# Two adapter layers on one core: another order of the setup's work on four engines, and of GpSimd's work for the combined weights

## The chip, the cores and the metric

The kernel runs on one core of a Trainium2 chip. The metric is the device time of one execution in microseconds (us). Before the change the median of three executions is 511.24 us (511.02 to 511.52). All data is float32; the comparison is with a float32 reference.

## The reference

`x` has 64 sequences of 64 tokens and 1024 features, so 4096 rows. Two layers are applied, each added to its input.

```python
# layer 0: an adapter chosen per sequence, rank 16
Bx  = jnp.einsum('bni,bri->bnr', x, B[adapter_ids])
x   = x + jnp.einsum('bnr,bor->bno', Bx, A[adapter_ids])
# layer 1: a dense product and a gated sum of 8 experts of rank 16
base   = jnp.einsum('btd,od->bto', x, W)
logits = jnp.einsum('btd,ed->bte', x, Wr) + bias_of_language        # 5.0 on one expert
topw, topi = jax.lax.top_k(logits, 2)
gates  = scatter of softmax(topw) to topi
h      = jnp.einsum('btd,erd->bter', x, A1)
x   = x + base + 2.0 * jnp.einsum('bter,bte,eor->bto', h, gates, B1)
```

## The kernel before, in words

**Tiles.** The 4096 rows are 32 tiles of 128 rows (two sequences each). Tiles 0 to 7 (K = 8) are handled one by one; tiles 8 to 31 are handled as 12 pairs. A float32 operand of a product is split into a high part (`_hi`, a rounded fp32r) and a low part (`_lo`, what is left), and TensorE (PE) multiplies hi by hi, hi by lo and lo by hi.

**Weights.** The columns [A1, Wr, W + identity] are turned in 18 units of 128x512: `turn_unit(u)` on PE (unit u is half `u % 2` of block `u // 2`), `w_hi_part(u)` on ScalarE (ACT), and the low part either on VectorE (DVE, `w_lo_part`) or, for units 1, 4, 5 and 8, as `subtract_hi(u)` on PE and `w_lo_part` on ACT. Units share PSUM banks, so a unit waits until the low part of the one before it in the bank is done (`UNIT_BANK_HAD`).

**One tile m.** `load_a(m)` and `load_b(m)` gather the adapter's rows by two indirect DMAs and one, issued from GpSimd's (POOL's) queue. `bT_part` and `aT_part` turn them on DVE; `a_raw` is a single buffer, so aT(m) waits for a_lo(m-1). `make_bx(m)` (PE), then a chain of small DVE and ACT steps (for tile 0 `bx_own_part`, `sum_bx`, `bx_part`; later `swap_part`, `bx_half_part`, `pair_part`, `bx_rest`) gives `bx_t`. ACT's `a_hi_part(m)` and POOL's `a_lo_part(m)` (DVE's for tiles 0 and 2) split a. `add_l0(m)` (PE) adds the first layer's product, and ACT and DVE split the sum (`x1_hi_part`, `x1_lo_part`). `make_part(n, 0..2)` (`first_part` in tile 0) are the products with the weights in three column parts. After part 0 DVE computes the gates in eleven small steps (`choose_experts`, `weigh_experts`, with ACT's `exp_part` between), the last of which writes `gated`; PE's `turn_gated(n)` stands between parts 1 and 2, waits for it and turns it, and `add_lora` ends the tile. ACT copies results out.

**Pairs.** For a pair of tiles q the columns 128 to 1023 of the product are made by a scheme of seven block products instead of eight. It needs combined weight blocks, T1 to T4: `t_chunk(c)`, seven dependent 128x448 tensor_tensors on POOL, makes T1, T2 and T4 of chunk c of four; `t3_chunk(c)` makes T3 (chunks 0 and 1 on DVE, 2 and 3 on POOL, three operations each); ACT's `t2_split` and `t3_split` make the high parts, and POOL's `t_low(k, c)` (k = 1 for T2, k = 2 for T3) the low parts. T1 is split at the first pair (`t1_hi` on ACT, `t1_low` on POOL), T4 by ACT and DVE at tile 7. Sums of x blocks S1 to S4 are split by ACT (`s1_hi` ...) and POOL (`s_lo`); `product(...)` makes a block product.

**Order.** Each engine runs a list of steps that is written out by hand, in program order; semaphores are the only link between engines. A step that waits holds back all steps behind it on its engine. POOL's list: gathers and a_lo for tile m, with the work on T between them. In particular POOL waits for `gated` of tile 7 (`pool.wait_ge(gate_step, GATE * K)`, line 566) before a_lo(9), and the first pair has two `t1_low` before the gather for tile 11 and two behind `a_lo(10)`. SyncE's queue (x loads, stores) has no step that the change touches.

Of the kernel before, what the change touches and what calls it, by code (L numbers as in the profile page):

```python
# [5 lines left out]
F32 = mybir.dt.float32  # L6
# [3 lines left out]
ALU = mybir.AluOpType  # L10
# [9 lines left out]
def two_adapter_layers(nc, x, adapter_ids, lang_ids, l0_A, l0_B, l1_W, l1_Wr, l1_A, l1_B, out):  # L20
# [43 lines left out]
    with ExitStack() as ctx:  # L64
# [345 lines left out]
        def _(pool):  # L410
# [13 lines left out]
            def reload_b(m):  # L424
                pool.wait_ge(bT_ready, m - 1)
                load_b(m)
# [105 lines left out]

            pool.wait_ge(w_lo_dve, len(LO_DVE))
            pool.wait_ge(w_lo_act, len(LO_ACT))
            t_chunk(0)
            pool.wait_ge(t_step, 7)
            for m in range(3, 3 + CB):
                a_lo_part(m, m + 1, max(m, 4))
                pool.wait_ge(a_lo_ready, m + 1)
                reload_b(m + 2)  # L540
                if m > 3:
                    reload_a(m + 1)
                if m - 2 < CB:
                    t_chunk(m - 2)
                    pool.wait_ge(t_step, 7 * (m - 1))
                else:
                    for c in range(T3_DVE, CB):
                        t3_chunk(c)
                    pool.wait_ge(t3_pool, 3 * (CB - T3_DVE))
                if m != 4:  # L550
                    t_low(*{3: (1, 0), 5: (1, 1), 6: (2, 0)}[m])
                    pool.wait_ge(t_lo, {3: 1, 5: 2, 6: 3}[m])
            a_lo_part(K - 1, K, K - 1)
# [3 lines left out]
            reload_a(K + 1)  # L557
            for c in range(2, CB):
                t_low(1, c)
            for c in range(1, CB):  # L560
                t_low(2, c)
            pool.wait_ge(t_lo, 2 * CB)
            a_lo_part(K, K + 1, K + 1)
            pool.wait_ge(a_lo_ready, K + 1)
            reload_b(K + 2)
            pool.wait_ge(gate_step, GATE * K)
            a_lo_part(K + 1, K + 2, K + 1)
            pool.wait_ge(a_lo_ready, K + 2)
            reload_b(K + 3)
            reload_a(K + 2)  # L570

            def s_lo(q, which, slot, raw):
                pool.wait_ge(ss_hi, 4 * q + which)
                nc.gpsimd.tensor_tensor(xs[:, slot, 1, :, :], raw, xs[:, slot, 0, :, :].bitcast(F32),  # L574
                                        ALU.subtract).then_inc(ss_lo, 1)

            def t1_low(c):
                pool.wait_ge(f_hi, CB + c + 1)
                nc.gpsimd.tensor_tensor(t_w[:, 0, 1, c, :], t_raw[:, 0, 1, c, :],  # L579
                                        t_w[:, 0, 0, c, :].bitcast(F32), ALU.subtract).then_inc(f_lo, 1)  # L580

# [12 lines left out]
            for q in range(PAIRS):  # L594
# [3 lines left out]
                s_lo(q, S2, s2_slot(q), xt[:, 1, chunks(1), :])  # L598
                if q == 0:
                    t1_low(0)  # L600
                    t1_low(1)
                    pool.wait_ge(f_lo, 2)
                if more:
                    reload_a(b + 2)
                pool.wait_ge(gate_step, GATE * (a + 1))
                s_lo(q, S1, s1_slot(q), xt[:, 1, chunks(0), :])
                s_lo(q, S4, s4_slot(q), s4[:, :, :])
                if more:
                    pool.wait_ge(ss_lo, 4 * q + S4)
                    a_lo_paired(a + 2, b + 2, b + 2)  # L610
                    if q == 0:
                        t1_low(2)
                        t1_low(3)
                        pool.wait_ge(f_lo, CB)
                    if b + 4 < T:
                        reload_b(a + 4)
                        reload_b(b + 4)
                    pool.wait_ge(bx_step, bx_count(b + 2))
                    a_lo_paired(b + 2, min(b + 4, T - 1), b + 2)
                    if b + 4 < T:  # L620
                        reload_a(a + 4)

        @block.tensor
        def _(pe):
# [201 lines left out]
            make_bx(0)  # L826
            sum_bx(0)
            subtract_hi(4)
            subtract_hi(5)
            turn_unit(8)  # L830
            subtract_hi(8)
            turn_unit(9)
            turn_unit(10)
            turn_unit(11)
            add_l0(0)
            first_part(0, HH, 0)
            first_part(0, HH, 1)
# [104 lines left out]
        def _(act):  # L942
# [212 lines left out]
            w_hi_part(6)  # L1155
            w_hi_part(7)
            w_hi_part(8)
            w_lo_part(4)
            a_hi_part(0)
            w_lo_part(5)  # L1160
            w_lo_part(8)
            w_hi_part(9)
            w_hi_part(10)
            x1_hi_part(0)
            w_hi_part(11)
# [16 lines left out]
            for n in range(1, K):  # L1182
# [9 lines left out]
                if n + 1 < K:  # L1192
                    x1_hi_part(n + 1)
                if 2 <= n < 2 + CB:
                    t2_split(n - 2)
                if n in (3, 5):
# [3 lines left out]
                if n == K - 2:  # L1200
                    for c in range(T3_DVE, CB):
                        t3_split(c)
                    put_part(K)
                if n == K - 1:
                    split_a(K)
                    put_part(K + 1)
                    for c in range(CB):
                        t_last_split(c)
# [43 lines left out]
        def _(dve):  # L1252
# [303 lines left out]
            wr_lo_part()  # L1556
            bT_part(0)
            bx_own_part(0)
            bx_part(0)
            aT_part(0)  # L1560
            w_lo_part(6)
            w_lo_part(7)
            a_lo_part(0)
            bT_part(1)
# [114 lines left out]
```

## Time and profile before

| | us |
|---|---|
| median of three executions | 511.24 |
| profiled execution, whole | 511.52 |
| its span, first to last instruction | 509.7 |
| PE busy in it | 498.9 |
| DVE, ACT, POOL busy | 388.2, 278.7, 285.9 |

Busy times are from the page. "Idle before" in a timeline row, in brackets, is how long the engine had done nothing, and behind the arrow stands what ended the wait. PEld is PE's loading of the stationary operand. DMA-issuing rows of POOL are its indirect gathers. Mean granted TensorE clock over the span: 0.992 of the full 2.4 GHz. The setup takes up to about 45 us, tiles 1 to 7 are finished at about 156 us, and the pairs follow, 29.3 us each.

### The profile page before, as it was taken

Reading aid. Unit: us, or ns where it says so; the run is one execution under the profiler, and the core shown is the slowest. Engines: PE = TensorE matmul, PEld = TensorE weight load, DVE = VectorE, ACT = ScalarE, POOL = GpSimd, SP = SyncE. Lnnn points to the kernel's source line nnn. Section 1 sums busy time; section 2 is a strip of 40 time slices with the busy share of each in tenths; the row PEclk is TensorE's granted clock in tenths of the full one; section 3 lists DMA queues with packets and bytes.
Section 4 is the critical chain, followed back from the end, with each engine's and each line's share of the span. In section 5 each row is a group of like instructions: output and inputs, shape, how many; then the busy total and the mean of one; then the engine's idle time right before and its main releaser. Section 6 shows DMA issues by size and latency. Waiting matters only on the chain.

```text
span 509.7 us, 9820 instructions
## 1 busy us (share of the span) xinstructions
PE 498.9 (98%) x3356; PEld 461.3 (91%) x3356; DVE 388.2 (76%) x914; ACT 278.7 (55%) x617; POOL 285.9 (56%) x253
## 2 busy tenths in 40 slices
PE   7799999999999999999999999999999999999997
PEld 6688999899989899999999999999999999999996
DVE  5679779698767969687886969778786978788622
ACT  4555443623557474756646485655647465664721
POOL 5441896898846847365455637445463745544320
PEclk9899999999999999999999999999999999999999
DMA  8933334423532443334343433344353334331201
GB/s 333 327 102 109 95 94 134 115 79 76 177 95 93 136 135 93 96 125 104 131 139 125 117 96 116 96 148 114 125 144 114 94 85 146 105 125 41 85 24 60
DMA packets 31158, 60.45 MB, mean 119 GB/s; under 512 B 4348, under 2 KB 20476, under 8 KB 31108
## 3 DMA queue, kind: packets, MB, share of 16 engines
q1 hardware_dynamic: 24432, 38.81, 24.2%
q0 software_dynamic: 6656, 20.98, 14.1%
q8 instruction: 27, 0.44, 0.4%
q14 instruction: 23, 0.19, 0.1%
q10 hardware_dynamic: 20, 0.03, 0.0%
HBM read 43.02 MB, written 16.78 MB: 117 GB/s over the span
## 4 chain that ended last, share of the span: by engine, by line
PE 92%; DVE 2%; POOL 2%; DMA 1%; ACT 1%; issue 1%; POOLq 0%; ACTq 0%; DVEq 0%
PE x_bank L793 23%; PE o_bank L747 17%; PE o_bank L793 16%; PE o_bank L784 13%; PE o_bank L760 6%; PE x_bank L666 5%; PE x_bank L760 3%; PE b_bank L642 3%; PE o_bank L736 3%; PE x_bank L627 1%; PE b_bank L627 1%; PE o_bank L627 1%; DMA a_near<-in_L_cond_A_dram,a_run 1%; POOL t_w L579 1%; DMA x_near<-in_x_dram 1%
## 5 line engine op out<-in xcount | busy, mean ns | idle before, releaser
L747 PE MATMUL o_bank<-w_hi,xs 128*128 128x324 f32 (+1 forms) x336 | 90.5, 343 | 0.0
L590 POOL TENSOR_TENSOR a_t<-a_raw,a_t 64x1024 fp32r<-64x1024 f32 x22 | 52.8, 2398 | 62.4 <-ACT a_t L965 58.7
L574 POOL TENSOR_TENSOR xs<-xt,xs 128x512 fp32r<-128x512 f32 x36 | 46.8, 1299 | 61.6 <-ACT xs L1055 52.6
L784 PE MATMUL o_bank<-w_hi,xs 128*128 128x264 f32 x384 | 75.0, 287 | 0.0
L413 POOL DMA_INDIRECT a_near<-in_L_cond_A_dram,a_run x58 | 55.7, 961 | 29.9 <-DVE a_raw L1391 15.8
L747 PEld LDWEIGHTS o_bank<-w_hi,xs 128*128 128x128 f32 x336 | 59.6, 188 | 5.5 <-issue 1.0
L793 PE MATMUL x_bank<-t_w,xs 128*128 128x448 f32 x288 | 63.9, 370 | 0.5 <-POOL t_w L579 0.5
L784 PEld LDWEIGHTS o_bank<-w_hi,xs 128*128 128x128 f32 x384 | 61.2, 188 | 0.9
L793 PEld LDWEIGHTS x_bank<-t_w,xs 128*128 128x128 f32 x288 | 53.2, 188 | 7.3 <-issue 2.7
L1391 DVE STREAM_TRANSPOSE a_raw<-a_near 128x1024 f32<-128x1024 f32 x29 | 59.4, 2049 | 0.3 <-POOL a_t L590 0.3
L793 PE MATMUL o_bank<-w_hi,xs 128*128 128x448 f32 x192 | 59.5, 370 | 0.0
L793 PE MATMUL x_bank<-w_hi,xs 128*128 128x448 f32 x192 | 59.4, 371 | 0.0
L747 PE MATMUL o_bank<-w_lo,xs 128*128 128x324 f32 (+1 forms) x168 | 56.8, 338 | 0.0
L1297 DVE STREAM_TRANSPOSE xt<-x_near 128x512 f32<-128x512 f32 x48 | 56.2, 1200 | 0.0
L784 PE MATMUL o_bank<-w_lo,xs 128*128 128x264 f32 x192 | 54.6, 284 | 0.0
L1254 DVE TENSOR_TENSOR xs<-x_bank,xs 128x512 fp32r<-128x512 f32 x64 | 43.0, 682 | 2.9 <-ACT xs L999 1.9
L419 POOL DMA_INDIRECT b_in<-in_L_cond_B_dram,b_run x32 | 31.0, 968 | 20.5 <-DVE a_t L1254 8.8
L965 ACT CAST a_t<-a_raw 128x1024 fp32r<-128x1024 f32 x32 | 33.4, 1044 | 14.4 <-DVE a_raw L1391 14.2
L1013 ACT COPY x_bank<-xt 128x512 f32<-128x512 f32 x48 | 28.4, 592 | 22.6 <-DVE xs L1254 12.9
L1476 DVE CAST gt_hi<-b_bank 128x128 fp32r<-128x128 f32 x32 | 9.3, 290 | 40.5 <-PE b_bank L627 40.5
L992 ACT COPY bx_pair<-bx_half 32x128 f32<-32x128 f32 x120 | 35.6, 296 | 8.2 <-DVE bx_half L1411 5.2
L793 PEld LDWEIGHTS o_bank<-w_hi,xs 128*128 128x128 f32 x192 | 36.1, 188 | 3.3
(166 smaller groups left out, 1155.4 us busy)
## 6 DMA issues: line engine op xcount, KB each, us to landing
out_dram<-out_sb SPq DMA_DIRECT2D x30, 512.0 KB, 3.2
x_near<-in_x_dram SPq DMA_DIRECT2D x104, 128.0 KB, 3.2
w_in<-in_L_cond_W_dram SPq DMA_DIRECT2D x6, 512.0 KB, 7.3
x_far<-in_x_dram SPq DMA_DIRECT2D x16, 128.0 KB, 8.9
x_near<-in_x_dram SPq DMA_DIRECT2D x2, 512.0 KB, 7.3
out_sb<-in_L_cond_W_dram SPq DMA_DIRECT2D x2, 512.0 KB, 14.9
a_near<-in_L_cond_A_dram,a_run POOLq DMA_INDIRECT x58, 3.4
out_dram<-out_sb SPq DMA_DIRECT2D x4, 224.0 KB, 2.1
```

The source lines that it names most:

```text
L413: pool.indirect_dma_start(a_in(m)[:, b, :], None, l0_A_runs, bass.IndirectOffsetOnAxis(ap=a_run[:, m * BPT + b:m * BPT + b + 1], axis=0),) ...
L574: nc.gpsimd.tensor_tensor(xs[:, slot, 1, :, :], raw, xs[:, slot, 0, :, :].bitcast(F32), ALU.subtract).then_inc(ss_lo, 1)
L590: nc.gpsimd.tensor_tensor(lower, a_raw[Q:P, :], lower.bitcast(F32), ALU.subtract)\
L747: mm = pe.matmul(O[part][:, 0:hi - lo], x1_at(n, c // CB, low)[:, c % CB, :], w[:, c, lo:hi], start=(k == 0), stop=(k == K3 - 1), skip_gro ...
L760: mm = pe.matmul(bank_out[:, skip:skip + hi - lo], gt[:, n % 2, :], lb[:, lo:hi], start=False, stop=(k == 2), skip_group_check=True)
L784: mm = pe.matmul(O[0][:, 0:hi - lo], xs[:, raw_slot(j, c // CB), low, c % CB, :], w[:, c, lo:hi], start=(k == 0), stop=(k == K3 - 1), skip ...
L793: mm = pe.matmul(bank_out[:, 0:HP], xs[:, slot, low, c, :], w[:, c, :], start=(start and k == 0), stop=(k == 3 * CB - 1), skip_group_check ...
L965: nc.scalar.copy(a_t[:, m % 2, :], a_raw[:, :]).then_inc(a_hi_ready, 1)
L992: nc.scalar.copy(bx_pair[q * SQ:(q + 1) * SQ, :], bx_half[o * SQ:(o + 1) * SQ, :]).then_inc(pair_ready, 1)
L1254: return nc.vector.tensor_tensor(dst, raw, hi.bitcast(F32), ALU.subtract)
L1297: nc.vector.transpose(xt[:, m % 2, chunks(h), :].rearrange("p k (g i) -> p k g i", i=SQ), src[:, chunks(h), :, :]).then_inc(turned_s, 1)
L1391: nc.vector.transpose(raw.rearrange("p (k i f) -> p f k i", k=C, i=SQ), a_in(m)[:, :, :].rearrange("p b (f r) -> p f b r", r=R)).then_inc( ...
```

## The change

It reorders work and computes nothing differently.

- PE: `sum_bx(0)` stands behind `subtract_hi(4)` and `subtract_hi(5)`; units 8 and 9 come ahead of `subtract_hi(8)`, `add_l0(0)` ahead of unit 10, and units 10 and 11 around the first product of `first_part`.
- ACT, setup: `a_hi_part(0)` ahead of `w_lo_part(4)`, (5) and `w_hi_part(8)`; `w_hi_part(9)` ahead of `w_lo_part(8)`; `x1_hi_part(0)` ahead of `w_hi_part(10)`.
- DVE, setup: `aT_part(0)` ahead of `bx_own_part(0)` and `bx_part(0)`, `a_lo_part(0)` right behind them.
- POOL: each `t_chunk` one tile later, `t3_chunk` from tile 6 to after the gathers for tiles 8 and 9, all `t_low` from tile 7 on, no wait for `gated` of tile 7 before a_lo(9), and all four `t1_low` behind `s_lo(S4)` of the first pair.
- ACT: `t2_split` one tile later, `t3_split` of chunks 2 and 3 in tile 7.

```diff
@@ POOL, tiles 3 to 9 @@
-            pool.wait_ge(w_lo_dve, len(LO_DVE))
-            pool.wait_ge(w_lo_act, len(LO_ACT))
-            t_chunk(0)
-            pool.wait_ge(t_step, 7)
             for m in range(3, 3 + CB):
                 a_lo_part(m, m + 1, max(m, 4))
                 pool.wait_ge(a_lo_ready, m + 1)
                 reload_b(m + 2)
                 if m > 3:
                     reload_a(m + 1)
-                if m - 2 < CB:
-                    t_chunk(m - 2)
-                    pool.wait_ge(t_step, 7 * (m - 1))
-                else:
-                    for c in range(T3_DVE, CB):
-                        t3_chunk(c)
-                    pool.wait_ge(t3_pool, 3 * (CB - T3_DVE))
-                if m != 4:
-                    t_low(*{3: (1, 0), 5: (1, 1), 6: (2, 0)}[m])
-                    pool.wait_ge(t_lo, {3: 1, 5: 2, 6: 3}[m])
+                else:
+                    pool.wait_ge(w_lo_dve, len(LO_DVE))
+                    pool.wait_ge(w_lo_act, len(LO_ACT))
+                t_chunk(m - 3)
+                pool.wait_ge(t_step, 7 * (m - 2))
             a_lo_part(K - 1, K, K - 1)
             pool.wait_ge(a_lo_ready, K)
             reload_b(K + 1)
             reload_a(K)
             reload_a(K + 1)
-            for c in range(2, CB):
-                t_low(1, c)
-            for c in range(1, CB):
-                t_low(2, c)
-            pool.wait_ge(t_lo, 2 * CB)
+            for c in range(T3_DVE, CB):
+                t3_chunk(c)
+            t_low(1, 0)
+            t_low(1, 1)
+            pool.wait_ge(t_lo, 2)
+            pool.wait_ge(t3_pool, 3 * (CB - T3_DVE))
             a_lo_part(K, K + 1, K + 1)
             pool.wait_ge(a_lo_ready, K + 1)
             reload_b(K + 2)
-            pool.wait_ge(gate_step, GATE * K)
+            t_low(1, 2)
+            t_low(1, 3)
+            t_low(2, 0)
+            pool.wait_ge(t_lo, 5)
             a_lo_part(K + 1, K + 2, K + 1)
             pool.wait_ge(a_lo_ready, K + 2)
+            for c in range(1, CB):
+                t_low(2, c)
             reload_b(K + 3)
             reload_a(K + 2)
@@ POOL, pairs @@
                 s_lo(q, S2, s2_slot(q), xt[:, 1, chunks(1), :])
-                if q == 0:
-                    t1_low(0)
-                    t1_low(1)
-                    pool.wait_ge(f_lo, 2)
                 if more:
                     reload_a(b + 2)
                 pool.wait_ge(gate_step, GATE * (a + 1))
                 s_lo(q, S1, s1_slot(q), xt[:, 1, chunks(0), :])
                 s_lo(q, S4, s4_slot(q), s4[:, :, :])
+                if q == 0:
+                    for c in range(CB):
+                        pool.wait_ge(f_hi, CB + c + 1)
+                        nc.gpsimd.tensor_tensor(t_w[:, 0, 1, c, :], t_raw[:, 0, 1, c, :],
+                                                t_w[:, 0, 0, c, :].bitcast(F32), ALU.subtract).then_inc(f_lo, 1)
                 if more:
                     pool.wait_ge(ss_lo, 4 * q + S4)
+                    if q == 0:
+                        pool.wait_ge(f_lo, CB)
                     a_lo_paired(a + 2, b + 2, b + 2)
-                    if q == 0:
-                        t1_low(2)
-                        t1_low(3)
-                        pool.wait_ge(f_lo, CB)
@@ PE, setup @@
             make_bx(0)
-            sum_bx(0)
             subtract_hi(4)
             subtract_hi(5)
+            sum_bx(0)
             turn_unit(8)
+            turn_unit(9)
             subtract_hi(8)
-            turn_unit(9)
+            add_l0(0)
             turn_unit(10)
+            first_part(0, HH, 0)
             turn_unit(11)
-            add_l0(0)
-            first_part(0, HH, 0)
             first_part(0, HH, 1)
@@ ACT, setup @@
             w_hi_part(7)
+            a_hi_part(0)
+            w_lo_part(4)
+            w_lo_part(5)
             w_hi_part(8)
-            w_lo_part(4)
-            a_hi_part(0)
-            w_lo_part(5)
+            w_hi_part(9)
             w_lo_part(8)
-            w_hi_part(9)
+            x1_hi_part(0)
             w_hi_part(10)
-            x1_hi_part(0)
@@ ACT, tiles 1 to 7 @@
-                if 2 <= n < 2 + CB:
-                    t2_split(n - 2)
+                if 3 <= n < 3 + CB:
+                    t2_split(n - 3)
...
                 if n == K - 2:
-                    for c in range(T3_DVE, CB):
-                        t3_split(c)
                     put_part(K)
                 if n == K - 1:
                     split_a(K)
+                    for c in range(T3_DVE, CB):
+                        t3_split(c)
                     put_part(K + 1)
@@ DVE, setup @@
             bT_part(0)
+            aT_part(0)
             bx_own_part(0)
             bx_part(0)
-            aT_part(0)
+            a_lo_part(0)
             w_lo_part(6)
             w_lo_part(7)
-            a_lo_part(0)
```

## Rows read from the trace of the kernel before

**Rows 1.** The page: busy time by engine; the chain that ended last, by engine.
```profile
PE 498.9 (98%) x3356; PEld 461.3 (91%) x3356; DVE 388.2 (76%) x914; ACT 278.7 (55%) x617; POOL 285.9 (56%) x253
...
PE 92%; DVE 2%; POOL 2%; DMA 1%; ACT 1%; issue 1%; POOLq 0%; ACTq 0%; DVEq 0%
```

**Rows 2.** PE's waits: line, for whom, us in total, times, longest.
```profile
PE x_bank L627 <- ACT w_lo L950: 2.0, 1, 2.0
...
PE x_bank L793 <- POOL t_w L579: 0.5, 1, 0.5
```

**Rows 3.** Stretches: from:to, length, busy us per engine, PEclk, DMA share, GB/s.
```profile
14.00:20.70 6.70, 3.49 (x25) 2.67 (x21) 5.84 (x8) 4.03 (x8) 1.90 (x4) 1.00 1.03 383
...
20.70:27.60 6.90, 6.90 (x25) 5.95 (x25) 4.99 (x7) 2.16 (x4) 3.17 (x4) 0.51 0.93 221
```

**Rows 4.** Timeline of PE, setup: start, us, line, out<-in, count [idle before].
```profile
14.53 0.49 PE L650 MATMUL b_bank<-bx_own,same_row 128*128 128x128 f32 x2 [0.41 <-DVE bx_own L1400]
...
20.77 1.95 PE L666 MATMUL x_bank<-bx_t,a_t 128*128 128x128 f32 x8
...
22.55 3.78 PE L736 MATMUL o_bank<-w_hi,xs 128*128 128x512 f32 x8
```

**Rows 5.** Timeline of POOL, DVE and ACT, setup; that gather's time to landing.
```profile
8.79 0.95 POOL L413 DMA_INDIRECT a_near<-in_L_cond_A_dram,a_run  x1 [0.30 <-issue]
...
a_near<-in_L_cond_A_dram,a_run POOLq DMA_INDIRECT x1, 6.6
...
15.64 2.05 DVE L1391 STREAM_TRANSPOSE a_raw<-a_near 128x1024 f32<-128x1024 f32 x1
...
18.84 1.22 DVE L1254 TENSOR_TENSOR a_t<-a_raw,a_t 64x1024 fp32r<-64x1024 f32 x1
...
19.16 0.59 ACT L950 CAST w_lo<-x_bank 128x512 fp32r<-128x512 f32 x1
```

**Rows 6.** Timeline of POOL and DVE side by side, tile 4.
```profile
111.07 2.39 POOL L445 TENSOR_TENSOR a_t<-a_raw,a_t 64x1024 fp32r<-64x1024 f32 x1
...
111.17 2.37 DVE L1423 CAST bx_hi<-bx_own 128x128 fp32r<-128x128 f32 x1
```

**Rows 7.** Timeline of DVE and PE's weight loads, gates of tile 2.
```profile
70.70 1.12 DVE L1465 TENSOR_SCALAR gate<-expert_no,top_no,weight 128x8 f32<-128x8 f32 x1
...
72.39 0.14 PEld L627 LDWEIGHTS b_bank<-ident,gated 128*128 128x128 f32 x1 [0.33 <-DVE gated L1470]
```

**Rows 8.** Timeline of POOL, 117 to 153 us.
```profile
117.33 1.15 POOL L523 TENSOR_TENSOR t_raw<-w_hi 128x448 f32<-128x448 f32 x1
...
135.27 5.62 POOL L530 TENSOR_TENSOR t_w<-t_raw,t_w 128x448 fp32r<-128x448 f32 x5
...
150.82 2.40 POOL L445 TENSOR_TENSOR a_t<-a_raw,a_t 64x1024 fp32r<-64x1024 f32 x1 [4.91 <-DVE gated L1470]
```

**Rows 9.** Timeline of DVE and PE, tile 7.
```profile
145.96 2.00 DVE L1391 STREAM_TRANSPOSE a_raw<-a_last 128x1024 f32<-128x1024 f32 x1
...
150.45 0.29 DVE L1470 TENSOR_TENSOR gated<-o_bank,gate 128x128 f32<-128x128 f32 x1
...
146.83 1.00 PE L666 MATMUL x_bank<-bx_t,a_t 128*128 128x128 f32 x8
...
151.31 0.27 PE L627 MATMUL b_bank<-ident,gated 128*128 128x128 f32 x1
```

**Rows 10.** First pair: gather's landing, timeline of POOL, DVE and PE.
```profile
a_near<-in_L_cond_A_dram,a_run POOLq DMA_INDIRECT x1, 4.5
...
173.21 2.26 POOL L579 TENSOR_TENSOR t_w<-t_raw,t_w 128x448 fp32r<-128x448 f32 x2
...
173.23 2.10 DVE L1391 STREAM_TRANSPOSE a_raw<-a_near 128x1024 f32<-128x1024 f32 x1 [0.29 <-POOL a_t L590]
...
178.53 0.35 DVE L1426 SCALAR_TENSOR_TENSOR bx_t<-bx_hi,minus_odd,bx_own 128x128 fp32r<-128x128 f32 x1
...
180.67 1.00 PE L666 MATMUL x_bank<-bx_t,a_t 128*128 128x128 f32 x8
```

More of the change, by code:

```diff
@@ L575, in s_lo @@
                                         ALU.subtract).then_inc(ss_lo, 1)
[L577 to L580, printed above, removed]
             def a_lo_paired(m, last_b, last_a):
```

## The prediction

> **What bounds the kernel now.** I read the page first: TensorE (PE) is busy for 498.9 of 509.7 us and makes up 92% of the chain that ended last [rows 1]. From there only two things count: what leaves PE idle or slow now, and what the change would newly make late for it. PE's waits answer the first. Two of them matter here: 2.0 us for a ScalarE (ACT) copy in the setup, and 0.5 us for a GpSimd (POOL) subtraction at the first pair [rows 2]. The table of stretches shows why the first is worth more than 2.0 us. From 14.0 to 20.7 us PE works for 3.49 of 6.7 us; then, from 20.7 to 27.6 us, it is fully busy but its granted clock is 0.51, the lower of its levels, 1.2 GHz [rows 3]. That stretch costs 6.9 x 0.49 = 3.4 us. After the setup PE has no waits until the pairs, so there the question is how much cover the moved POOL work had. The profiled execution took 511.52 us (span 509.7 and 1.82 around it), 0.28 above the median of 511.24.
>
> **The change, part by part.**
>
> *Setup, VectorE (DVE), ACT and PE order.* aT(0), the transpose of tile 0's adapter rows, now stands ahead of the bx products of tile 0. Its data sets its start: the second gather is issued at 8.79 and lands 6.6 us later, at 15.4 [rows 5]. Before, DVE made bx_own while it waited and aT(0) ran from 15.64. Now aT(0) runs 15.45 to 17.4, bx_own follows at 17.3 to 17.6, and PE, which has sum_bx behind its two subtractions, is idle from about 14.9 (two subtractions and no more after make_bx) to 17.65; before, sum_bx ran at 14.53 [rows 4]. What that delays: DVE's bx_hi and bx_t end 1.2 us after sum_bx starts, at 18.85; ACT's copy of aT(0) is ahead of its w_lo(4), w_lo(5) and w_hi(8) now (17.45 to 18.5, then three copies that end 0.5 apart, of 0.59 each [rows 5], to 20.0), so turn_unit(9) starts at 19.1 and subtract_hi(8) at 20.05. a_lo(0) follows bx_t directly and ends at about 20.0, where it ended at 20.06 [rows 5]. So add_l0(0) starts at 20.3 to 20.5, a little before the 20.77 of now [rows 4], but units 10 and 11, which had been turned before it, are still to come. At the lower clock add_l0(0) and the two units, eight 128-wide passes each time, take 1.6 to 1.7 and eight 512-column products 3.6 (the 1.95 and 3.78 of [rows 4] less the overlap): first_part(0, HH) ends at 27.2 instead of 26.3. 0.9 us of low-clock work is 0.45 at the high clock. Bounds: +0.9 if the low stretch lasts longer, and -2.9 if the clock doesn't fall. In that case the same queue, with ACT's x1 copy at 21.7 as its last wait, ends at 24.1, 2.2 us earlier, and 0.6 of low clock behind it is saved too. An idle stretch as long as the one that preceded the fall is still there, only earlier, and an earlier fall may also end earlier; I take +0.2.
>
> *POOL, tiles 3 to 6.* Each t_chunk is seven tensor_tensors. It is moved behind one more a_lo, and the waits on ACT's copies that each a_lo has pull POOL back to the old times: a_lo(4), (5), (6), (7) begin within 0.3 us of now. Nothing there: DVE's small steps meet the same POOL stream in tile 2, where PE waited 0.33 us for `gated` [rows 7]. ACT's splits move by one tile and stay well ahead of POOL's use of them in tile 7.
>
> *POOL, tile 7.* This is the largest term. At 135.27 POOL had only five t_lows left [rows 8]. Now it still has six t3 operations of 1.15 [rows 8], 7.0 us with the short gaps between dependent ones, and eight t_lows (5.62/5 = 1.12 each). In the new order: t3 135.27 to 142.3, two t_lows to 144.6, a_lo(8) (2.40, [rows 8]) to 147.05. add_l0(8) wanted it at 146.83, in effect 147.0 after the last product [rows 9]: 0.25 us late. aT(9) on DVE must wait for a_lo(8), as both use a_raw. It ran at 145.96.
>
> The second part is a lock. While POOL runs a tensor_tensor, a DVE cast or two-input operation on SBUF data waits for its end: bx_hi, a 128x128 cast, began 0.1 us behind an a_lo of 2.39 and took 2.37 [rows 6], and one 8-column gate step took 1.12 beside a 1.15 us POOL step [rows 7]. The Trainium skill, "SBUF — State Buffer", section "SBUF: two separate sides", calls the pair of ports that VectorE and GpSimd share an exclusive lock and not a split of bandwidth. By that rule the steps below wait for whole POOL instructions, as the rows just shown do; by a split each would at most double and the sum would lose some 3 us of this term. So bx_all(9), ready at 144.8, is held by a_lo(8) to 147.1; bx_own, bx_hi, bx_t follow by 148.0; aT(9) runs 148.0 to 150.0, 2.0 later than now. POOL issues b(10) (0.95, as in [rows 5]) and from 148.35 runs three t_lows to 151.75. Then a_lo(9) follows, which now no longer waits for `gated` of tile 7: before, POOL stood idle for 4.91 us for exactly that [rows 8]. From aT(9)'s start to the end of `gated` is 150.74 - 145.96 = 4.8 us undisturbed [rows 9], so the gate steps fall at 151.5 to 152.8, and a_lo(9) holds the port from 151.85 to 154.25. The t_lows of T3 follow it without a pause. One gate step slips into the gap, the next waits for a 1.12 us t_low or does not: `gated` is ready between 154.9 and 156.2, I take 155.4. PE wants it at 151.31, in effect 151.5 [rows 9]. The delay at turn_gated(7) is 155.4 + 0.1 - 151.5 = **+4.0 us**. Bounds: +0.45 (every gate step slips past: 150.74 + 1.2 = 151.9) and +4.8.
>
> *The clock behind that stall.* An idle PE of 3.7 us in a row is longer than the 2.0 that preceded the only fall in this trace. If it falls as there, 6.9 us run at 0.51, of which some lies in the idle time itself (I take 2): (6.9 - 2.0) x 0.49 = **+2.4**. Bounds 0 and +3.4.
>
> *POOL, first pair.* The four t1_lows stand behind s_lo(S4) now. POOL no longer does two of them ahead of its gather for tile 11, and PE's 0.5 us wait for the last two [rows 2] goes: they are done 4 x 1.13 after S4, at 173.5 by the present clock of events, and PE wants them at 175.2. But a_lo(10), which ended just ahead of the last two t1_lows at 173.21 (2.26 us for the two, [rows 10]), comes behind all four and ends at 175.95. DVE's aT(11) waits for it; it started at 173.23, and its chain to the end of bx_t(10) is 178.88 - 173.23 = 5.65 us [rows 10], so bx_t(10) is ready at 181.65. PE wants it at 180.67 [rows 10], 0.5 earlier without its old wait: a new stall of 1.5. Net **+1.0**, bounds -0.5 (DVE makes it up) and +1.5.
>
> Sum on the profiled execution: 0.2 + 4.0 + 2.4 + 1.0 = +7.6, 519.1; beside the median 0.28 less, **518.8 us**.
>
> **The rivals.**
>
> *No fall of the clock in tile 7.* All else as forecast: 518.8 - 2.4 = 516.4. For it: PE is fully busy on both sides of the stall, which it was not at 14 to 20 us.
>
> *The gates slip past the lock, and POOL is late all the same.* If b(10) lands later than the 4.5 us that a like gather took [rows 10], a_lo(9) starts later and the gates are done at 151.9 (+0.45). But POOL has its last t_lows in front of reload_a(10), which ends its issue at 161.5; with 4.5 us to landing from 160.5 it is in at 165.0, where aT(10) wanted it at 162.4. `gated` of tile 8 is then 1.4 late for PE, the 0.5 wait goes, and add_l0(10) stalls 2.7: 0.2 + 0.45 + 1.4 - 0.5 + 2.7 = +4.2, 515.5.
>
> *The other side: the setup's clock stays up.* With aT(0) first, PE's idle times are split otherwise (2.8, 0.6, 0.3 us); if none brings the clock down the setup gains 2.9. It decides only where POOL's late work costs less than that, which needs the gates past the lock (+0.45), DVE catching up at the pair (-0.5), and no late gather: -2.9, 508.3. Against it: the long idle stretch is longer than before.
>
> *Nothing happens.* The moved POOL work fits in its idle times (the 4.91 us are the largest) and PE never sees it: 511.2. Against it: 10.4 us of work (7.0 and three t_lows) are moved behind 135.27, more than twice that one.
>
> *Both setup and tile 7 at their upper bounds*: above 521.
>
> **How the numbers follow.** Forecast 0.45, with 516.5 to 521 as its own range; no clock fall 0.22; gates slip 0.15; the other side 0.08; nothing 0.05; above 521 0.05. The range 513.5 to 521 leaves out the last three, 0.18. A measurement of this kernel tells about 0.2%, 1.0 us, from no change: faster by more 0.08, within 0.05, slower 0.87.
>
> **What would show it.** Right: PE idle from 14.9 to 17.6 before sum_bx; a_lo(8) ending near 147; a wait of PE for `gated` (the transpose into b_bank) of 3 to 4.5 us near 151, with long 8-column DVE steps beside an a_lo; a granted clock of about 0.5 behind it; PE's wait for t_w gone and one before add_l0(10) in its place. Wrong: a_lo(8) well before 147, or gate steps of 0.2 us beside a_lo(9), or a setup at full clock.

## The result and the profile after

The changed kernel takes 523.5 us (median of 4 runs, 522.82 to 524.15) against 511.3 us before: ratio 1.0239, 95% interval 1.0221 to 1.0256. It is slower, as forecast, but by 12.2 us and not by 7.6, and so outside the range. The profiled execution took 523.29 us (span 521.5) against 511.52 (509.7): +11.8 us of span to find.

The page of the changed kernel, busy time and granted clock in 40 slices of 13 us:

```profile
PE 500.6 (96%) x3356; PEld 462.6 (89%) x3356; DVE 394.6 (76%) x914; ACT 278.2 (53%) x617; POOL 285.1 (55%) x253
...
PE   6799999999958989999999999999999999999997
...
PEclk9799999999996999999999999999999999999999
```

PE has the same 3,356 matmuls as in [rows 1] and only 1.7 us more busy time, so most of the loss is idle time. The deepest dip after the setup is the 12th slice, 143 to 156 us, and the slice behind it has a clock of 0.6. The 13th and 15th slices, at 8, are the shallower ones. PE's waits in the changed kernel, the answer to [rows 2]:

```profile
PE b_bank L618 <- DVE gated L1461: 8.4, 1, 8.4
...
PE x_bank L657 <- DVE bx_t L1417: 1.4, 1, 1.4
```

The wait for t_w is gone, and one for `gated` of 8.4 us stands on top. To share out the 11.8 us, take the start of each `add_l0` on PE in both traces:

| stretch of PE | before | after | difference |
|---|---|---|---|
| start to add_l0(8) | 146.83 | 145.99 | -0.8 |
| add_l0(8) to add_l0(9): tile 7 | 9.58 | 20.75 | +11.2 |
| add_l0(9) to add_l0(12): first pair | 53.53 | 55.06 | +1.5 |
| add_l0(12) to the end | 299.8 | 299.7 | 0 |

Tile 7 in the changed kernel, the timelines of POOL, DVE and PE (compare [rows 8, 9]):

```profile
125.14 2.40 POOL L445 TENSOR_TENSOR a_t<-a_raw,a_t 64x1024 fp32r<-64x1024 f32 x1
...
143.19 2.39 POOL L445 TENSOR_TENSOR a_t<-a_raw,a_t 64x1024 fp32r<-64x1024 f32 x1
...
146.87 3.48 POOL L530 TENSOR_TENSOR t_w<-t_raw,t_w 128x448 fp32r<-128x448 f32 x3
153.92 2.34 POOL L445 TENSOR_TENSOR a_t<-a_raw,a_t 64x1024 fp32r<-64x1024 f32 x1 [3.57 <-ACT a_t L956]
156.33 3.31 POOL L530 TENSOR_TENSOR t_w<-t_raw,t_w 128x448 fp32r<-128x448 f32 x3
...
140.97 1.13 DVE L1412 TENSOR_TENSOR bx_own<-bx_all,own 128x128 f32<-128x128 f32 x1
142.14 1.06 DVE L1414 CAST bx_hi<-bx_own 128x128 fp32r<-128x128 f32 x1
143.24 2.50 DVE L1417 SCALAR_TENSOR_TENSOR bx_t<-bx_hi,minus_odd,bx_own 128x128 fp32r<-128x128 f32 x1
145.66 0.28 DVE L1402 TENSOR_TENSOR bx_half<-b_bank,bx_swap 128x128 f32<-128x128 f32 x1
147.33 0.85 DVE L1410 TENSOR_TENSOR bx_all<-bx_half,bx_pair 128x128 f32<-128x128 f32 x1 [1.39 <-ACT bx_pair L983]
148.21 1.13 DVE L1412 TENSOR_TENSOR bx_own<-bx_all,own 128x128 f32<-128x128 f32 x1
149.37 1.06 DVE L1414 CAST bx_hi<-bx_own 128x128 fp32r<-128x128 f32 x1
...
150.74 1.97 DVE L1382 STREAM_TRANSPOSE a_raw<-a_last 128x1024 f32<-128x1024 f32 x1
...
154.40 1.87 DVE L1452 TENSOR_TENSOR weight<-weight,expd 128x1 f32<-128x1 f32 x1
...
156.39 1.10 DVE L1456 TENSOR_SCALAR gate<-expert_no,top_no,weight 128x8 f32<-128x8 f32 x1
157.52 1.05 DVE L1459 TENSOR_TENSOR gate<-gate 128x8 f32<-128x8 f32 x1
...
158.95 0.48 PE L618 MATMUL b_bank<-ident,gated 128*128 128x128 f32 x1 [8.38 <-DVE gated L1461]
```

Read DVE's rows from the top. The first two belong to the chain of bx(8). They run beside POOL's two t_lows (140.74 to 143.12) and take 1.13 and 1.06, where 0.29 and 0.23 are usual. That pushes bx_t(8), the last step of this chain, into a_lo(8) (143.19), which holds it for 2.50 where it takes 0.35 undisturbed. Only behind it can bx_half(9) start, then ACT's four copies, so bx_all(9) starts at 147.33 and not at once behind a_lo(8). By then POOL is in its three t_lows, and each holds one step of the chain of bx(9): 0.85, 1.13 and 1.06, where 0.29, 0.29 and 0.23 are usual. aT(9) starts at 150.74. Then a_lo(9) holds a step on one column for 1.87, and two of the t_lows behind it hold a gate step each. The stretches show what the clock adds (the columns here: from:to, length, busy us of PE, DVE and the others, PEclk, DMA):

```profile
154.00:155.00 1.00, 0.00 (x0) 0.00 (x0) 0.92 (x3) 1.00 (x3) 1.00 (x1) 0.80 0.00 0
155.00:158.95 3.95, 0.00 (x0) 0.00 (x1) 3.88 (x6) 1.84 (x4) 3.87 (x4) 0.50 0.00 0
158.95:164.60 5.65, 5.65 (x21) 5.65 (x22) 2.93 (x7) 3.07 (x7) 3.55 (x4) 0.50 0.29 109
```

The clock falls at about 154.6, in PE's idle time. Behind the wait PE works at half speed for at least these 5.65 us, which costs 5.65 / 2 = 2.8 us. 8.4 + 2.8 is tile 7's 11.2.

### The profile page after: what moved, and what is told of

The parts are those of the page before. It is cut to its first block, busy times and chain, and to the rows that moved or that the text cites. A ratio compares the mean times of both kernels' runs of the same rounds, so it can differ in the third digit from the quotient of the medians.

```text
span 521.5 us, 9815 instructions
## 1 busy us (share of the span) xinstructions
PE 500.6 (96%) x3356; PEld 462.6 (89%) x3356; DVE 394.6 (76%) x914; ACT 278.2 (53%) x617; POOL 285.1 (55%) x253
## 4 chain that ended last, share of the span: by engine, by line
PE 61%; ACT 1%; issue 1%; POOL 1%; DVE 1%; DVEq 0%; ACTq 0%; POOLq 0%
PE x_bank L784 21%; PE o_bank L784 15%; PE o_bank L775 13%; PE o_bank L751 4%; PE x_bank L657 3%; PE x_bank L751 3%; PE b_bank L633 2%; PE b_bank L618 1%; POOL a_t L582 0%; ACT bx_pair L983 0%; POOL t_w L599 0%; DVE xs L1245 0%; ACT a_t L956 0%; ACT x_bank L1004 0%; ACT xs L1024 0%
## 5 line engine op out<-in xcount | busy, mean ns | idle before, releaser
L738 PE MATMUL o_bank<-w_hi,xs 128*128 128x324 f32 (+1 forms) x336 | 92.0, 348 | 0.0
L738 PEld LDWEIGHTS o_bank<-w_hi,xs 128*128 128x128 f32 x336 | 61.1, 193 | 5.5 <-issue 1.0
L775 PEld LDWEIGHTS o_bank<-w_hi,xs 128*128 128x128 f32 x384 | 61.4, 189 | 0.9
L784 PEld LDWEIGHTS o_bank<-w_hi,xs 128*128 128x128 f32 x192 | 36.1, 188 | 3.3
```

Source lines behind the costliest of these rows:

```text
L738: mm = pe.matmul(O[part][:, 0:hi - lo], x1_at(n, c // CB, low)[:, c % CB, :], w[:, c, lo:hi], start=(k == 0), stop=(k == K3 - 1), skip_gro ...
L775: mm = pe.matmul(O[0][:, 0:hi - lo], xs[:, raw_slot(j, c // CB), low, c % CB, :], w[:, c, lo:hi], start=(k == 0), stop=(k == K3 - 1), skip ...
L784: mm = pe.matmul(bank_out[:, 0:HP], xs[:, slot, low, c, :], w[:, c, :], start=(start and k == 0), stop=(k == 3 * CB - 1), skip_group_check ...
```

## The experiments

The theory from the two traces: tile 7's loss comes from POOL's queue, by two locks (DVE steps held while POOL works), one of a_lo(9) and the last t_lows on the gates (called A below) and one of a_lo(8) and the three t_lows on the chain of bx(9) (B), and the clock falls behind the stall. The rivals: the setup or the pair loses more than forecast, or the lateness of aT(9) alone decides.

Three kernels make one part of the change each, on the kernel before.

**setup_only**: the reordered setup of PE, ACT and DVE alone, the three "setup" hunks of the diff; of DVE's:

```diff
+            aT_part(0)
             bx_own_part(0)
             bx_part(0)
-            aT_part(0)
```

> The kernel before with the setup part of the change alone (orders of PE, ACT and DVE up to tile 0's first products). From the two traces: add_lora of tile 0 starts 0.7 us earlier after the change, and the stretch at the lower clock is as long (6.8 us) but begins 2.6 us earlier, while PE is idle or waiting. Theory: 0.7 us faster, 510.6. Rival (the order of the setup costs time, as forecast): +0.2, 511.5. Rival (the clock's fall moved by chance, not by the order): no difference over several executions, 511.3.

Measured: 510.84 us, ratio 0.9998 (0.9984 to 1.0013) in 12 runs. The 0.7 us gain that its expectation took from one trace isn't there. DVE's aT(0) does run first, and PE waits 3.5 us for bx_own, but the end is the same.

**tiles_only**: POOL's order in tiles 3 to 9 and ACT's splits alone, as in the diff; its core:

```diff
-                if m - 2 < CB:
-                    t_chunk(m - 2)
+                t_chunk(m - 3)
...
-            pool.wait_ge(gate_step, GATE * K)
+            t_low(1, 2)
+            t_low(1, 3)
+            t_low(2, 0)
```

> The kernel before with only the moved POOL work of tiles 3 to 9, the removed wait for `gated` of tile 7 and ACT's moved splits. Theory: this is nearly all of the loss: 8.4 us idle of PE before turn_gated(7) and 2.7 us of lower clock behind it, +11.1, 522.4; the pair keeps its 0.5 us wait at t_w. Rival (the three parts act on each other, the setup's shift being needed for the long stall): under +6, below 517.5.

Measured: 520.89 us, ratio 1.0205 (1.0172 to 1.0237): +10.1 us, nearly all of the loss. Its trace has the same wait of PE for `gated`, 8.4 us, and tile 7 takes 19.9 us.

**pairs_only**: the t1_lows of the first pair behind S4 alone.

```diff
-                if q == 0:
-                    t1_low(0)
-                    t1_low(1)
-                    pool.wait_ge(f_lo, 2)
...
                 s_lo(q, S4, s4_slot(q), s4[:, :, :])
+                if q == 0:
+                    for c in range(CB):
+                        ...
```

> The kernel before with only the four t1_low moved behind s_lo(S4) in the first pair. Theory: a_lo(10) ends 2.8 us later, aT(11), the gates of tile 9 and bx_t(10) behind it, PE waits 1.4 us before add_l0(10) and no longer 0.5 us before the product with T1: +1.0, 512.2. Rival (the new wait comes only from the stall of tile 7 ahead of it): -0.5, 510.8.

Measured: 513.21 us, ratio 1.0045 (1.0029 to 1.0062): +2.4 us, where +1.0 was expected. Its trace shows the 1.4 us wait before add_l0(10) and, which I had not reckoned with, a fall of the clock that begins some 1.5 us behind a wait as short as that. Timeline of PE, then PE's stretches:

```profile
180.07 1.11 PE L660 MATMUL x_bank<-bx_t,a_t 128*128 128x128 f32 x8 [1.41 <-DVE bx_t L1420]
```
```profile
21.20:24.90 3.70, 3.70 (x13) 0.54 1.13 233
24.90:27.60 2.70, 2.70 (x18) 1.00 0.65 207
180.00:182.00 2.00, 1.93 (x13) 0.91 0.00 0
182.00:184.00 2.00, 2.00 (x7) 0.50 0.00 0
184.00:186.00 2.00, 2.00 (x10) 0.74 0.11 47
```

About 3.4 us at half speed are 1.7 us more: +2.7 from add_l0(9) to add_l0(12), against +1.5 in the full change, where the same 1.41 us wait left the clock at 1.00. The first two rows show the same chance in the setup, whose instructions are those of the kernel before: the low stretch lasted about 3.7 us here and 6.9 us in [rows 3].

**before_no_gate_wait**: the kernel before without POOL's wait for `gated` of tile 7.

```diff
-            pool.wait_ge(gate_step, GATE * K)
             a_lo_part(K + 1, K + 2, K + 1)
```

> The kernel before without POOL's wait for `gated` of tile 7 ahead of a_lo(9), nothing else. Theory (DVE steps on SBUF data are held while a POOL tensor_tensor runs): a_lo(9) starts when ACT's a_hi(9) is done, at 149.1 instead of 150.8, holds the gate step of weight[:,1] from 149.7 to 151.5, `gated` ends at 152.6 instead of 150.7, PE waits about 1.2 us: +1.2, 512.5. Rival (only program order and semaphores matter): `gated` stays at 150.7, no difference, 511.3.

Measured: 511.11 us, ratio 1.0006 (0.999 to 1.0022). In the total it can't be seen. In the trace it can: a_lo(9) now starts as soon as its data is there, holds a one-column step for 2.13 us, and `gated` comes at 151.98 instead of 150.45 [rows 9]; tile 7 takes 11.2 us instead of 9.6. Part of it is not seen in the total because the first pair, add_l0(9) to add_l0(12), takes 53.0 us in this trace and 53.5 in that of the kernel before: PE's 0.5 us wait for t_w [rows 2] isn't there. It is missing in the traces of setup_only and tiles_only too, which keep POOL's order in the pair, so it comes and goes. Timeline of POOL and DVE:

```profile
148.89 2.38 POOL L445 TENSOR_TENSOR a_t<-a_raw,a_t 64x1024 fp32r<-64x1024 f32 x1 [3.47 <-DMA b_in<-in_L_cond_B_dram,b_run]
...
149.16 2.13 DVE L1460 TENSOR_TENSOR weight<-weight,expd 128x1 f32<-128x1 f32 x1
...
151.98 0.29 DVE L1469 TENSOR_TENSOR gated<-o_bank,gate 128x128 f32<-128x128 f32 x1
```

Next, the changed kernel with one thing repaired at a time.

**after_gate_wait**: that wait back.

```diff
             pool.wait_ge(t_lo, 5)
+            pool.wait_ge(gate_step, GATE * K)
             a_lo_part(K + 1, K + 2, K + 1)
```

> The kernel after with one line back: GpSimd waits for all gate steps of tile 7 before a_lo(9). If the loss comes from a_lo(9) and the last t_lows holding the gate steps (theory A), the gate chain runs at about 0.3 us a step: gated at about 155.5 instead of 158.6, the wait of TensorE before it 5.3 us instead of 8.4, time about 520.0. If the loss comes from the t_lows and t3 in front of a_lo(9), that hold the chain of bx(9) and aT(9) (theory B), only those 3 us come back and no more; if aT(9) alone decided (rival), nothing comes back: 523.3. Were the whole stall due to the missing wait, it would be 511.3.

Measured: 520.93 us, ratio 1.0199 (1.016 to 1.0237). PE's wait is 4.9 us, and tile 7 takes 17.3 us instead of 20.8: -3.4. All gate steps run at 0.15 to 0.29 us; aT(9) stays late, at 150.61. So the missing wait was 3.4 us of tile 7's loss, and no more. In the span only 2.8 of them are left (518.7 against 521.5), as PE's wait before add_l0(10) is now 2.0 us instead of 1.4.

**after_lows_late**: with that, the three t_lows behind a_lo(9).

```diff
-            t_low(1, 2)
-            t_low(1, 3)
-            t_low(2, 0)
-            pool.wait_ge(t_lo, 5)
+            pool.wait_ge(gate_step, GATE * K)
             a_lo_part(K + 1, K + 2, K + 1)
             pool.wait_ge(a_lo_ready, K + 2)
-            for c in range(1, CB):
+            t_low(1, 2)
+            t_low(1, 3)
+            for c in range(CB):
                 t_low(2, c)
```

> The kernel after, with the gate wait back and t_low(1,2), t_low(1,3) and t_low(2,0) moved behind a_lo(9). Theory B: the chain of bx(9) is then held by nothing but a_lo(8) (which still holds bx_t(8) to about 145.7); aT(9) at about 147.5 instead of 150.7, gated at about 152.3, the wait of TensorE about 2 us, time about 514.5, and less or none of the clock fall behind it. If the t_lows did not hold that chain, aT(9) stays at 150.7 and the time at that of after_gate_wait.

Measured: 521.86 us, ratio 1.0217 (1.0182 to 1.0252): no gain over after_gate_wait. Yet tile 7 came out as theory B said: the chain of bx(9) runs at 0.29, 0.29 and 0.23, PE's wait for `gated` is 2.8 us, its clock stays at 1.00, and the tile takes 12.6 us. The time went elsewhere: PE has a new wait of 4.2 us, for POOL's low parts of S3, with a fall of the clock (0.50 from 170 to 172 us), and the first pair takes 61.4 us instead of 55.1. The timeline of POOL:

```profile
156.79 8.26 POOL L530 TENSOR_TENSOR t_w<-t_raw,t_w 128x448 fp32r<-128x448 f32 x6
165.18 0.96 POOL L419 DMA_INDIRECT b_in<-in_L_cond_B_dram,b_run  x1
...
168.65 2.50 POOL L570 TENSOR_TENSOR xs<-xt,xs 128x512 fp32r<-128x512 f32 x2
```

Six t_lows and three gathers (two more follow the one shown) now stand in front of the low parts of S3 and S2, which start at 168.65; PE wants S3's at 165.8. The work that was pushed out of tile 7 is due in the first pair.

**lows_only**: the kernel before, with only the eight t_lows placed as in the changed kernel (two ahead of a_lo(8), three ahead of a_lo(9), three behind) and no gate wait. The t_chunks and t3 keep their old places.

```diff
-                if m != 4:
-                    t_low(*{3: (1, 0), 5: (1, 1), 6: (2, 0)}[m])
-                    pool.wait_ge(t_lo, {3: 1, 5: 2, 6: 3}[m])
...
-            for c in range(2, CB):
-                t_low(1, c)
-            for c in range(1, CB):
-                t_low(2, c)
-            pool.wait_ge(t_lo, 2 * CB)
+            t_low(1, 0)
+            t_low(1, 1)
+            pool.wait_ge(t_lo, 2)
             a_lo_part(K, K + 1, K + 1)
...
-            pool.wait_ge(gate_step, GATE * K)
+            t_low(1, 2)
+            t_low(1, 3)
+            t_low(2, 0)
+            pool.wait_ge(t_lo, 5)
             a_lo_part(K + 1, K + 2, K + 1)
...
+            for c in range(1, CB):
+                t_low(2, c)
```

> The kernel before, with only the eight t_low steps placed as in after and the wait on the gate taken away; the t_chunks and t3 keep the order of before. Theory B says that GpSimd's queue is then early enough: a_lo(8) waits for its a_hi and not for t3 and t_lows, so bx_t(8) is held about 1.6 us less, and the three t_lows still run beside the chain of bx(9), from about 144 on: aT(9) at about 148, gated at about 154, a wait of TensorE of 3 to 4 us and perhaps no fall of its clock: about 515. If the place of the t_lows made no difference (rival), all of the loss came with the later t_chunks: 511.3. If it made all of it: 521.

Measured: 515.45 us, ratio 1.0102 (1.007 to 1.0134): +4.5 us. That is the time expected, but by luck: it comes another way. Tile 7 takes 9.59 us, as before: POOL idles 5.4 us ahead of a_lo(8), bx_t(8) is not held, aT(9) runs at 144.44, and the last gate step starts at 148.94. So tile 7's whole loss needs the later t_chunks and t3 as well. The +3.7 us of this trace lie in the first pair. Timeline of POOL, DVE and PE:

```profile
151.47 4.15 POOL L530 TENSOR_TENSOR t_w<-t_raw,t_w 128x448 fp32r<-128x448 f32 x3
155.76 1.17 POOL L419 DMA_INDIRECT b_in<-in_L_cond_B_dram,b_run  x1
...
159.45 2.55 POOL L574 TENSOR_TENSOR xs<-xt,xs 128x512 fp32r<-128x512 f32 x2
161.94 2.25 POOL L579 TENSOR_TENSOR t_w<-t_raw,t_w 128x448 fp32r<-128x448 f32 x2
...
159.10 5.65 DVE L1330 TENSOR_TENSOR s<-xt 128x512 f32<-128x512 f32 x1
...
169.56 0.33 PE L627 MATMUL b_bank<-ident,gated 128*128 128x128 f32 x1 [3.32 <-DVE gated L1470]
```

The three t_lows behind a_lo(9) push the gathers and the first sums back until they meet DVE's s, a step that took 0.75 in the kernel before; here it ends only when four POOL steps have passed, at 164.7. What follows on DVE, aT(10) and the gates of tile 8, is late for PE by 3.3 us. The granted clock stayed at 1.00 through this wait and behind it (162 to 174 us).

**after_memset3** and **after_copy3** ask what it is in a POOL step that holds DVE. Both have other steps in the place of the three t_lows ahead of a_lo(9), and so leave these three low parts out of the result. The memsets (the copies are `tensor_copy` of w_lo into the same places, 128x896 once and 128x448 three times):

```diff
-            t_low(1, 2)
-            t_low(1, 3)
-            t_low(2, 0)
+            for r in range(2):
...
+                nc.gpsimd.memset(t_w[:, 1, 1, 2:4, :].bitcast(F32), 0.0).then_inc(fill, 1)
...
+            for k, c in ((1, 2), (1, 3), (2, 0)):
+                nc.gpsimd.memset(t_w[:, k, 1, c, :].bitcast(F32), 0.0).then_inc(t_lo, 1)
```

> The kernel after, with the three t_lows in front of a_lo(9) replaced by five memsets of about the same total time (3.4 us): the low parts of these three blocks are zero, so this part of the result is left out. If GpSimd's reading holds VectorE's steps, the chain of bx(9) (bx_all, bx_own, bx_hi) runs free at 0.29, 0.29 and 0.23 us instead of 0.85, 1.13 and 1.06, and aT(9) starts about 2.2 us earlier. If any activity of GpSimd holds them, they stay as in after.

> The kernel after, with the three t_lows in front of a_lo(9) replaced by four copies on GpSimd, with one input each (other data stands in these three low parts, so this part of the result is left out). If one input is read with nothing to hold, the chain of bx(9) runs free as with the memsets; if a read of any kind holds VectorE's two-input steps, bx_all and bx_own take as long as the copy that runs beside them.

Measured: 520.07 and 521.31 us, one run each; what counts is the trace. DVE beside the memsets (145.56 to 148.62 on POOL), then beside the copies (147.10 to 149.72):

```profile
146.03 0.29 DVE L1418 TENSOR_TENSOR bx_all<-bx_half,bx_pair 128x128 f32<-128x128 f32 x1 [1.39 <-ACT bx_pair L991]
146.36 0.29 DVE L1420 TENSOR_TENSOR bx_own<-bx_all,own 128x128 f32<-128x128 f32 x1
146.68 0.70 DVE L1422 CAST bx_hi<-bx_own 128x128 fp32r<-128x128 f32 x1
```
```profile
147.57 0.60 DVE L1418 TENSOR_TENSOR bx_all<-bx_half,bx_pair 128x128 f32<-128x128 f32 x1 [1.39 <-ACT bx_pair L991]
148.21 0.58 DVE L1420 TENSOR_TENSOR bx_own<-bx_all,own 128x128 f32<-128x128 f32 x1
148.83 0.47 DVE L1422 CAST bx_hi<-bx_own 128x128 fp32r<-128x128 f32 x1
```

The two-input steps run free (0.29) beside POOL steps that only write and are held (0.60, 0.58) by ones that read. The one-input cast, 0.23 undisturbed, is held by both (0.70, 0.47). The expectation for the memsets was right for bx_all and bx_own and wrong for bx_hi. The Trainium skill, "SBUF — State Buffer", section "SBUF: two separate sides", makes the same distinction: two SBUF inputs on VectorE contend only with a GpSimd operation that reads SBUF, a step in a two-port mode with any. These rows agree if the cast runs in such a mode, which no run here shows by itself. PE's wait for `gated` fell from 8.4 to 6.6 us with the memsets and to 7.2 with the copies, so the t_lows in front of a_lo(9) are worth 1.8 us of it, and the hold of bx_t(8) by a_lo(8), 2.50 us in both, is not touched.

Two kernels try the clock.

**after_warm7**: the changed kernel, with 66 extra matmuls while PE waits in tile 7. Their result is overwritten.

```diff
-            def turn_gated(n, sums_read):
+            def turn_gated(n, sums_read, warm=0):
+                pe.wait_ge(bx_step, sums_read)
+                for _ in range(warm):
+                    pe.matmul(GT, w_hi[:, 0, 0:P], w_hi[:, 1, 0:P], start=True, stop=True, skip_group_check=True)
                 pe.wait_ge(gate_step, GATE * (n + 1))
-                pe.wait_ge(bx_step, sums_read)
...
-                turn_gated(n, bx_count(bx_made(n) - 1) + 1)
+                turn_gated(n, bx_count(bx_made(n) - 1) + 1, 66 if n == K - 1 else 0)
```

> The kernel after, with 66 extra 128x128 matmuls of TensorE into the gate bank (their result is overwritten) while it waits for the gated of tile 7. The wait for gated is still 8.4 us from the last useful matmul to the turning. If the clock's fall at 155 is due to TensorE's idleness, the granted clock stays near 1.0 and 2.7 us come back: 520.6. If the clock falls for another reason (rival), the time stays at 523.3 or rises.

Measured: 520.71 us, ratio 1.02 (1.0165 to 1.0236): +10.0, where the changed kernel has +12.2. But the clock did not stay up. PE's timeline and stretches:

```profile
148.78 7.48 PE L745 MATMUL b_bank<-w_hi 128*128 128x128 f32 x66
157.28 0.41 PE L618 MATMUL b_bank<-ident,gated 128*128 128x128 f32 x1 [1.02 <-DVE gated L1463]
```
```profile
156.00:157.00 1.00, 0.26 (x3) 1.00 0.00 0
157.00:158.00 1.00, 0.72 (x3) 0.70 0.00 0
...
160.00:161.00 1.00, 1.00 (x6) 0.59 0.27 90
161.00:162.00 1.00, 1.00 (x8) 1.00 0.85 242
```

It fell at about 157.4 and was back at 160.8, some 3.4 us instead of the 10 from 154.6 on. The expected 2.7 us did not come back: tile 7 takes 19.7 us instead of 20.8, 1.1 less. So the total near 520.6, the time expected, is luck. With PE at work the fall came later and was shorter, so it goes with the stall; but the 1.0 us of idle time that was left, behind narrow matmuls, came ahead of one all the same. The span is 2.7 us shorter than that of the changed kernel, and the other 1.7 lie ahead of add_l0(8), which starts at 144.30: the setup's low stretch was shorter in this execution.

**warm_setup**: the kernel before, with seven 128x512 matmuls ahead of unit 9's turning, in the bank that this turning overwrites.

```diff
-            def turn_unit(u):
+            def turn_unit(u, warm=0):
...
+                for _ in range(warm):
+                    pe.matmul(UNIT_BANK[u][:, :], minus_ident[:, :], w_hi[:, chunks(0), 0:P], start=True, stop=True,
+                              skip_group_check=True)
                 turn_chunks(UNIT_BANK[u], weight_in(b), h).then_inc(w_psum, 1)
...
-            turn_unit(9)
+            turn_unit(9, 7)
```

> The kernel before, with 7 extra 128x512 matmuls in the setup, in the bank of weight unit 9 ahead of its turning, in the 2.0 us in which TensorE waits for w_lo(8); their result is overwritten. If the low clock of 20.7 to 27.6 follows from TensorE's waits in the setup, the fall does not come or is shorter, and up to 3.4 us go: 508. If the fall comes anyway (earlier idle stretches decide), no difference: 511.3. If the extra matmuls delay unit 9 and so w_hi(9): 0.3 us slower.

Measured: 508.32 us against 510.72 of the kernel before, measured beside it, ratio 0.9959 (0.9939 to 0.998), in 10 runs. It is 2.4 us faster than the kernel before, and so faster than the changed kernel too. Its PE, timeline and the stretches of [rows 3]:

```profile
17.12 1.86 PE L694 MATMUL o_bank<-w_hi,minus_ident 128*128 128x512 f32 x7
...
19.79 0.69 PE L627 MATMUL x_bank<-ident,w_in 128*128 128x128 f32 x4 [0.35 <-ACT w_lo L953]
```
```profile
14.00:20.70 6.70, 5.15 (x33) 1.00 1.03 387
20.70:27.60 6.90, 6.67 (x41) 1.00 0.91 219
```

The 2.0 us wait is down to 0.35, as work that computes nothing fills it. Unit 10 starts 0.1 us earlier than before, and the low stretch isn't there: add_l0(1) starts at 38.59 instead of 41.54. The Trainium skill, "TensorE: Matmul & The Clock Gate", Part 1, says that a gate sets the clock by how busy TensorE has been of late. This pair of traces agrees: with the wait filled the fall is gone, and 2.95 us with it.

## Why the prediction was wrong

*Direction and the kind of mechanism held.* PE's long wait is the one named, turn_gated(7) for `gated`, with DVE steps held by POOL ahead of it, a clock fall behind it, the t_w wait gone and one before add_l0(10) in its place.

*The step that failed is the size of tile 7's stall: 4.0 forecast, 8.4 measured*, above even its upper bound of 4.8. PE reached add_l0(8) 0.84 us earlier than in the kernel before (145.99 against 146.83), so times are compared here as distances from that point:
- aT(9) was put 1.2 us behind it (148.0 - 146.83) and came 4.75 behind it (150.74 - 145.99): **3.6 of the 4.4 us missing**. I let bx_all(9) be ready at 144.8 and the rest of the chain run free behind a_lo(8). In fact the two t_lows ahead of a_lo(8) held steps of bx(8), so that a_lo(8) held bx_t(8), the step in front of bx_half(9) and of ACT's copies, and then the three t_lows met bx_all(9), bx_own(9) and bx_hi(9). The lock that I had applied to the gates I had not applied to every step of the chain ahead of them. after_lows_late shows both: without the three t_lows aT(9) starts 5.3 us behind the start of a_lo(8), in the changed kernel 7.55, and in the kernel before 3.7. So the three t_lows make 2.2 us of it and what a_lo(8) held makes most of the rest.
- From aT(9) to PE's transpose of `gated` I took 7.5 us, with one slip through the lock; it was 8.2, three steps held: +0.7. Restoring the gate wait gives 3.4 us back in after_gate_wait.
- PE wanted `gated` 4.6 us behind the start of add_l0(8), at 150.6, where I had 4.7: +0.1.

One assumption was off the other way. I had a_lo(4) to a_lo(7) begin within 0.3 us of their old times, and a_lo(8) end at 147.05; a_lo(7) began at 125.14 instead of 126.57, and a_lo(8) ended at 145.58. 0.8 of these 1.4 us are the same earlier arrival as PE's; the rest came by ACT's a_hi(7), for which a_lo(7) had waited 1.05 us in the kernel before. POOL was thus earlier than forecast, and the stall was longer all the same.

*The reason that I gave for it, that POOL's work is too late, is right only as a whole.* lows_only shows that the t_lows' new places cost tile 7 nothing as long as t_chunks and t3 are done early.

*The clock in tile 7*: 2.4 forecast, 2.8 measured. The size is near, but by parts that offset each other: I took a low stretch of 6.9 us with 2 of it in the idle time, and it was some 10 us long with 4.3 in the idle time.

*Setup*: +0.2 forecast; alone it makes no difference (0.9998). In the trace of the change sum_bx (17.46) and add_l0(0) (20.53) came where they were put, and the low stretch is as long as before, about 6.8 us, only earlier; PE's idle time before sum_bx came in two parts, 1.9 and 1.1 us. The -0.8 of the table says nothing: with the setup of the kernel before, add_l0(1) starts at 41.54 in one trace and at 39.94 in another (pairs_only).

*First pair*: +1.0 forecast, +1.5 in the trace of the change: the wait of 1.41 is as worked out (1.5), and add_l0(11) adds 0.4, since ACT's copies into x_bank are late too. Alone it measured +2.4, with the clock's fall as the part that I had left out. The 0.5 that I gave back for the t_w wait is a wait that only some traces of the old order have; against a trace without it (53.0) the pair loses 2.1.

*The rivals.* The clock did fall, POOL was late without the gates slipping past, and the setup's clock did not stay up by itself, though warm_setup shows that it would have been worth what that rival said (2.95 measured, 2.9 worked out). The low bound of +0.45 for the stall, used in two rivals, was wrong by my own numbers: with aT(9) at 148.0 and 4.8 us to the end of `gated`, it is 152.8 + 0.1 - 151.5 = +1.4.

*Open:* the later t_chunks were not run without the moved t_lows, so their share of tile 7 is known only as what lows_only and after_lows_late leave: 0 us of loss in the one, 3.0 in the other, 11.2 with both. Behind which waits the clock falls is open too (see the last section).

## What to carry to other kernels

Where VectorE and GpSimd work side by side, walk the lock through every SBUF step of the chain that the slow engine's new work will meet, and not only the last ones; a queue that is full moves its lateness on, so giving one stall back (after_lows_late) can cost the next. Price a stall of TensorE with and without a fall of its clock: where it fell that cost 1.7 to 3.0 us on top of the stall itself, and behind waits of 2.0 to 3.3 us it three times did not fall. And look for such a stall where it is cheap to fill: seven matmuls that compute nothing were worth 2.4 us in the setup, and no order of the work tried here was faster than the kernel before.

## What was not expected of the hardware

- A DVE step of 0.75 us took 5.65 beside four POOL steps in a row (lows_only): the hold isn't bounded by one POOL instruction. It had started at 159.10, 0.35 us ahead of the first of the four.
- A two-input step on a single column (128x1), 0.16 us undisturbed, was held for 1.87 and 2.13 us: being small doesn't protect a step. The two one-column steps ahead of it ran free, 0.15 and 0.16 us, beside the same a_lo(9).
- The clock fell behind waits of 1.0 us (after_warm7), 1.4 (pairs_only) and 2.0 (the setup), and in or behind those of 4.2 to 8.4. It did not behind waits of 1.4 (the changed kernel, before_no_gate_wait), 2.0 (after_gate_wait), 2.8 (after_lows_late) and 3.3 us (lows_only). So the length of the wait alone does not tell; what does stays open. The setup's low stretch was about 3.7 us in one execution and 6.9 in another, of the same instructions. Differences below about 1.6 us between single traces of this kernel say nothing.
